# Attention: which engine copies the third and the last turned block row of a head

## What was changed

Row 2 of a head goes from ScalarE to VectorE, and row 3 from VectorE to ScalarE. In program order VectorE's copy moves from the step with `n % 4 == 2` to the one with `n % 4 == 1`, ahead of that step's maximum and rotary products; ScalarE's last copy moves from the step with `n % 4 == 1` to the one with `n % 4 == 2`, ahead of that step's exponential. TensorE's waits follow the new owners.

```diff
             def evacuated(b, g):
-                if g % CH == CH - 1:
+                if g % CH == CH - 2:
                     pe.wait_ge(s.at_evD, b * AH + g // CH + 1)
                 else:
-                    pe.wait_ge(s.at_evA, (b * AH + g // CH) * (CH - 1) + g % CH + 1)
+                    pe.wait_ge(s.at_evA, (b * AH + g // CH) * (CH - 1) + min(g % CH + 1, CH - 1))
...
                 g = due(n, 3, made, prior)
-                if g is not None and g % CH < CH - 1:
+                if g is not None and g % CH != CH - 2:
                     h, i = g // CH, g % CH
                     act.wait_ge(s.at_turned, b * UNITS + g + 1)
...
                 g = due(n, 3, made, prior)
-                if g is not None and g % CH == CH - 1:
+                if g is not None and g % CH == CH - 2:
                     h = g // CH
                     dve.wait_ge(s.at_turned, b * UNITS + g + 1)
                     if h >= 4 or prior:
                         dve.wait_ge(s.at_pv, b * APAIRS + h // 2 - 1)
-                    dve.tensor_copy(turned_rows(PT[h % 4], CH - 1), psT[g % 2][:, :].rearrange("p (j x) -> p j x", x=128))\
+                    dve.tensor_copy(turned_rows(PT[h % 4], CH - 2), psT[g % 2][:, 0:(CH - 1) * 128].rearrange("p (j x) -> p j x", x=128))\
                         .then_inc(s.at_evD, 1)
```

## The program it belongs to

```python
scores = (q @ k.T) * scale          # 512 x 512 for one head
scores = where(causal, scores, -inf)
p = softmax(scores, axis=-1)
o = p @ v                           # v: 64 latent columns, shared by all heads
out = concat_heads(o) @ w_vo        # value up-projection and output projection in one
```

## Where the time went without the edit

| what | value |
|---|---|
| median time | 2066.06 us |
| profiled execution, its own time | 2067.18 us |
| its span | 2065.4 us |
| mean granted TensorE clock | 0.950 |
| 1670 to 1770 us (attention): busy PE, DVE, ACT, POOL | 93.37, 51.95, 50.60, 39.43 us |
| 1870 to 1970 us (attention): busy PE, DVE, ACT, POOL | 91.27, 53.42, 50.60, 39.32 us |
| granted clock in these two stretches | 0.98 and 1.00 |

### Its profile

One profiled execution on the slowest core, in us unless ns is written; L12 is line 12 of the kernel. 1 busy time (PEld: TensorE's weight loads), 2 busy tenths in 40 slices (PEclk: granted clock), 3 DMA queues, 4 the chain that ended last, 5 costly groups with the idle time before them and its releaser, 6 DMA issues. The chain is left out here.

```text
span 2065.4 us, 32789 instructions
## 1 busy us (share of the span) xinstructions
PE 1799.9 (87%) x11504; PEld 1437.3 (70%) x11504; DVE 1370.9 (66%) x2036; ACT 1066.2 (52%) x1807; POOL 826.5 (40%) x825
## 2 busy tenths in 40 slices
PE   5689998998998989999999976488887989898997
PEld 3367877777877777778778865367765667676765
DVE  6667877777687687778678752487764555645553
ACT  4366666666566566566566651111114545545452
POOL 4115455555455555355455453011103434434341
PEclk8799999999999999999999997599997999999999
DMA  4103322222232322332332321500000000000000
GB/s 134 41 27 82 77 86 85 69 75 83 74 88 73 83 75 75 85 80 72 85 86 63 71 74 41 194 0 1 0 8 30 1 1 11 1 10 0 11 1 11
DMA packets 175873, 111.95 MB, mean 54 GB/s; under 512 B 8788, under 2 KB 172408, under 8 KB 175480
## 3 DMA queue, kind: packets, MB, share of 16 engines
q1 hardware_dynamic: 174952, 108.56, 19.1%
q10 hardware_dynamic: 784, 1.47, 0.2%
HBM read 107.12 MB, written 2.88 MB: 53 GB/s over the span
## 5 line engine op out<-in xcount | busy, mean ns | idle before, releaser
L799 DVE SCALAR_TENSOR_TENSOR conv<-piece,w,conv 128x1022 f32<-128x1022 f32 (+2 forms) x480 | 611.3, 1276 | 58.2 <-ACT conv L616 48.6
L77 PE MATMUL piece<-xnT_hi,w_hi 128*128 128x512 f32 x768 | 324.4, 422 | 35.2 <-DVE conv L799 21.6
L79 PE MATMUL piece<-xnT_hi,w_lo 128*128 128x512 f32 x768 | 303.6, 395 | 0.0
L78 PE MATMUL piece<-xnT_lo,w_hi 128*128 128x512 f32 x768 | 303.1, 395 | 0.0
L616 ACT ACTIVATE conv<-piece,w 128x1024 f32<-128x1024 f32 x160 | 177.7, 1111 | 156.6 <-PE piece L79 156.2
L2127 DVE TENSOR_REDUCE at_nm<-at_S 128x1 f32<-128x128 f32 (+3 forms) x256 | 119.5, 485 | 190.7 <-PE at_S L1919 190.1
L2047 ACT ACTIVATE at_P<-at_S,at_nm 128x128 f32<-128x128 f32 (+3 forms) x256 | 136.0, 531 | 158.6 <-DVE at_nm L2127 157.7
L627 ACT ACTIVATE conv<-conv 128x1024 f32<-128x1024 f32 x160 | 169.3, 1058 | 90.1 <-DVE conv L799 89.4
L1127 POOL TENSOR_TENSOR conv<-conv,ecs 128x1024 f32<-128x1024 f32 x48 | 115.1, 2397 | 214.6 <-PE scan L341 214.6
L77 PEld LDWEIGHTS piece<-xnT_hi,w_hi 128*128 128x128 f32 x768 | 146.6, 191 | 73.6 <-issue 27.2
L79 PEld LDWEIGHTS piece<-xnT_hi,w_lo 128*128 128x128 f32 x768 | 146.0, 190 | 33.4
(11 more groups left out here) (281 smaller groups left out, 3982.0 us busy)
## 6 DMA issues: line engine op xcount, KB each, us to landing
L<-cs_rows SPq DMA_DIRECT2D x64, 512.0 KB, 5.2
ecs<-ecs_rows SPq DMA_DIRECT2D x48, 512.0 KB, 5.5
rsB<-rs_rows SPq DMA_DIRECT2D x128, 128.0 KB, 3.0
w<-in_w_pack SPq DMA_DIRECT2D x16, 778.0 KB, 5.2
conv<-in_x SPq DMA_DIRECT2D x8, 512.0 KB, 5.9
wo<-in_w_out SPq DMA_DIRECT2D x8, 256.0 KB, 2.8
mi_ew<-in_expert_w SPq DMA_DIRECT2D x1, 2048.0 KB
conv<-in_woT SPq DMA_DIRECT2D x1, 2048.0 KB, 16.5
```

The costliest lines, as they stand in the source:

```text
L77: pe.matmul(out, w[0], x[0], start=first, stop=False)
L78: pe.matmul(out, w[0], x[1], start=False, stop=False)
L79: return pe.matmul(out, w[1], x[0], start=False, stop=last)
L799: dve.scalar_tensor_tensor(dst, piece[slot][:, :, 0:T - k], tap_w(u, ch, TAPS - 1 - k), dst, ALU.mult, ALU.add)\
```

## Expected

The prediction took TensorE in attention as setting the pace, with 32.8 us of removable waits for VectorE's last-row copy; about three quarters, 24 us, was counted on: 2066 - 24 = 2042 us, range 2029 to 2058 us.

## On the chip

The kernel now needs 1.8% less time.

The kernel after takes 2032.42 us as the median of four runs (2029.77 to 2032.97), the kernel before 2066.39 us (2063.26 to 2067.04). The ratio over the runs is 0.9822 with a 95% interval of 0.9804 to 0.984 (the two medians by themselves give 0.9836, inside it): faster by 34.0 us by the medians, where 24 us were forecast. The profiled execution took 2029.77 us, its span is 2028.0 us, 37.4 us less than that of the one profiled before.

The account below looks back on a forecast made before the run.

Parts of the forecast that it names:

- TensorE sets the pace and loses it at this wait: Attention, turn of a head's second block row: TensorE, busy 91 to 93 of 100 us, waits 32.8 us in 53 heads.
- both copies fit into idle time: VectorE's copy, at most 0.68 us, and ScalarE's, some 0.60 us, each fit 1.8 us idle a head before maximum or exponential.
- The slower ending: Copies delay the 256-wide maximum and 384-wide exponential; TensorE waits 0.6 us in 64 heads, about 2072 us; chance of slower 0.08.
- the size of the removable wait: TensorE's waits for VectorE's last-row copy: 32.8 us removable, about three quarters of it, 24 us, counted on as gain.
- what comes back: TensorE, once earlier, meets third and fourth rows' exponentials, so only about three quarters of 32.8 us was counted on.
- the bank as the one limit: Second row's turn: TensorE waits for the bank that VectorE's late copy must free; the change frees it before rotary products end.
- a little more: Gain possible beyond the 2033 us reached if all the wait goes, as the maxima come earlier too; no size given.

## Looking back

### Why the forecast was right in direction and too small

**Main cause.** In a steady head VectorE had three things to do in a row before its next 384-wide maximum: two products of 0.68 us (two rotary ones, or one and the normalisation of the outputs) and then the copy of the last turned block row, again 0.68 us. TensorE needed two things out of this stretch: the bank that the copy frees, and the third row's exponential, with ScalarE's copies behind it. The change takes the copy out of the stretch, which brings both forward. The turn (transpose) of a head's second block row came 0.71 us after the start of the product ahead of it, and now comes 0.07 us after. Summed over all turns of the profiled executions, TensorE lost 47.3 us in this way before and loses 13.9 us after; the difference of 33.4 us answers to the 34.0 us measured. With the last row alone moved to ScalarE, and nothing given to VectorE, the kernel took 2031.05 us against 2032.42 us for the change: this move is the whole gain, within the noise.

**Right: TensorE sets the pace and loses it at this wait.** The forecast took 32.8 us of waits for VectorE's copy of the last row as removable. They are gone, with 2.7 us of waits for its new copy of the third row in their place, and TensorE is busy 96 to 98 of 100 us in the middle of attention, from 91 to 93. The forecast named only the rotary products as what the copy stood behind; in every other head the second product is the normalisation.

**Right: both copies fit into idle time.** ScalarE's 512-wide copy takes 0.59 us, and its idle time ahead of the 384-wide exponential fell from 117.3 to 52.4 us; VectorE's 384-wide copy takes 0.55 us. The slower ending that the forecast named, exponentials delayed by these copies, did not come: at the median the third row's exponential starts 1.35 us behind the product that ends its scores, from 1.94 us, and the second row's 0.76 us, from 0.73 us. But that VectorE takes the third row is no part of the gain. With that row's copy put behind the rotary products, and the split between the engines kept, the kernel took 2090.37 us.

**Wrong: the size of the removable wait.** The forecast counted three quarters of 32.8 us, 24 us. But 32.8 us is the idle time that the profile books, 0.48 us at a typical second row's turn, from the modelled end of a matmul that is shown as 0.23 us long, while a turn that does not wait starts 0.07 us after the start of that matmul. From start to start the delay was 0.64 us there and 41.3 us over all turns of second rows, of which 0.9 us are left. The Trainium skill, page Perfetto Trace Analysis, section Tensor Engine Instruction (MATMUL, LD_WEIGHTS), says that the profiler estimates the end of such an instruction from its size and a delay of SBUF. How the end is come by no run here shows; what the trace shows is that the next matmul starts 0.16 us ahead of it.

**Near in size, in other places: what comes back.** The forecast held back a quarter, some 8 us, for exponentials of the third and fourth rows that TensorE would meet next. The turns of first, third and fourth rows did lose 7.0 us more than before (13.0 against 6.0 us), but 6.1 us of this fell in the last three heads of a sequence and the first two of the next, mostly to waits for copies. In all other heads together 0.9 us came back, so the exponentials of the third and fourth rows became no general limit. That the measured gain is so close to the whole of the 32.8 us is chance: the wait was 8.5 us larger than booked, and 7.9 us stayed or came back.

**Wrong in its weight: the bank as the one limit.** The forecast put the gain on the bank and held earlier maxima to be worth "a little more". The runs show two limits of like size. With VectorE's copy only moved ahead of the rotary products, the bank came free early and the kernel took 2070.63 us, ratio 1.0015 (1.0004 to 1.0026): the wait moved on to the turns of the third and fourth rows, 0.77 and 0.71 us, behind the exponential that had not become earlier. With the maximum put ahead of the copy, and the copy left behind the rotary products, the kernel took 2094.0 us, as the bank then came free later. Added to the kernel after, a delay of the third row's maximum alone costs 17.3 us and a delay of the bank alone 21.9 us (14.7 and 19.3 us where each is set against the kernel before of its own series). These two do not have to add up to 34 us: in the kernel before, the late bank held TensorE up at the second rows' turns, and the third and fourth rows' turns lost only 4.5 us to the late exponential and its copies, against 24.7 us with the maximum alone late. The delay of the bank that was added was also somewhat smaller, 0.47 us in place of 0.64.

**The order of a queue.** With VectorE's copy only moved ahead of the rotary products, VectorE idled 0.71 us ahead of the copy, and the rotary product stood behind it although the queries that it reads had been ready for some 2 us. The Trainium skill, page PSUM — Partial Sum Buffer, section Engine vs sequencer instructions, says that the queues of ScalarE and VectorE are strict FIFO; this trace agrees.

**The clock.** The profile before has a mean granted clock of 0.91 and 0.89 in two stretches of 15 us (1665 to 1695 us), the one after 1.00 there (the 2.4 GHz level), and 0.88 and 0.90 near its end (2025 to 2055 us). It is not the main cause: with VectorE's copy only moved ahead of the rotary products the profile shows 1.00 from 1665 to 1695 us too, and the kernel is no faster than before. An upper estimate from these four rows is 15 x (0.09 + 0.11 + 0.12 + 0.10) = 6 us of the profiled execution before. How much of it bears on the medians stays open.

### What to carry to other kernels

Look for what an engine does, in program order, between two results that the pace-setting engine waits for; a copy that can go to another engine's idle slot may be holding up both of them, and then moving it within the same queue does not help. Before a wait is called the limit, ask which wait stands next behind it, and whether the change moves that one as well. Size a wait of TensorE by the distance from start to start against a place without the wait, over all places, not by the idle time that is booked: for every kernel here, the change in the sum of these delays came within 6 us of the change in its time against the kernel before.

### What the runs showed that was not expected

Moving VectorE's copy ahead of the rotary products ended TensorE's waits for the bank, 41.3 us in all from start to start, and was worth nothing by itself (2070.63 us against 2068.14 us), since the next waits, for the exponential and the copies behind it, took up the whole of it. On VectorE a 512-wide maximum over a tile in SBUF took 0.676 us, about as long as the one over PSUM in the same run (0.682 us).
